# Another order of the first blocks in a two-layer graph kernel

### What is the reference?

```python
h = lorentz_linear(x, W, b, scale)
q = lorentz_linear(h, Wq, bq, scale_q)
k = lorentz_linear(h, Wk, bk, scale_k)
qm = concatenate([-q[:, :1], q[:, 1:]])
att = sigmoid((2 + 2 * (qm @ k.T)) / att_scale + att_bias)
support = (adj * att) @ h            # then each row divided by its Lorentz norm
x = layernorm(x + support / denorm)
# second layer
h_neigh = (adj @ x + x) / max(rowsum(adj) + 1, 1)
out = relu(concatenate([x, h_neigh]) @ W1 + b1)
x = layernorm(x + out / norm(out))

def lorentz_linear(x, W, b, scale):
    h = x @ W.T + b
    time = sigmoid(h[:, :1]) * exp(scale) + 1.1
    s = (time * time - 1) / sum(h[:, 1:] ** 2)
    return concatenate([time, h[:, 1:] * sqrt(s)])
```

### What does the change do?

It moves calls in the first steps of all four engines, and adds none. On TensorE block 0 is turned ahead of block 2's linear step, and block 1's turning and h's third turning go behind the first three score tiles. On ScalarE block 0's stack goes ahead of block 1's high part, the first three sigmoids ahead of block 1's stack, and h's third copy and block 2's high part ahead of the fourth sigmoid. On VectorE the constants go behind the first ratio, block 0's scaling ahead of block 1's ratio, three products ahead of the second query swap and block 2's scaling. On GpSimd block 0's low part goes ahead of block 1's power. `ratio_h` gets a wait for the exponentials that `constants` had waited for.

```diff
@@ TensorE
             linear_qk(1)
             turn_h(1)
             linear_h(2)
+            turn_qk(0)
             linear_qk(2)
-            turn_qk(0)
-            turn_qk(1)
-            turn_h(2)
             for s in range(BOTH):
...
                 if s == 0:
+                    turn_qk(1)
                     linear_qk(3)
+                    turn_h(2)
                 else:
                     support(s - 1)
@@ ScalarE
             square_h(2)
+            stack(0)
             high(1)
             square_qk(2)
-            stack(0)
+            attention(0, (0, 1, 2))
             stack(1)
+            rows_h(2)
             high(2)
-            for s in range(BOTH):
+            attention(0, (3,))
+            stack(2)
+            square_qk(3)
+            for s in range(1, BOTH):
...
-                if s == 0:
-                    square_qk(3)
@@ VectorE
             def ratio_h(n):
+                dve.wait_ge(m["exps_ready"], 1)
                 dve.wait_ge(m["sig_h_ready"], n + 1)
...
+            ratio_h(0)
             constants()
-            ratio_h(0)
             scale_h(0)
             ratio_h(1)
             scale_h(1)
             ratio_qk(0)
+            scale_qk(0)
             ratio_qk(1)
-            scale_qk(0)
+            ratio_h(2)
             scale_qk(1)
-            ratio_h(2)
             swap_queries(0)
+            scale_h(2)
             ratio_qk(2)
-            scale_h(2)
+            product(0, (0, 1, 2))
+            swap_queries(1)
             scale_qk(2)
-            swap_queries(1)
-            for s in range(BOTH):
+            product(0, (3,))
+            ratio_qk(3)
+            for s in range(1, BOTH):
...
-                if s == 0:
-                    ratio_qk(3)
@@ GpSimd
             factor_qk(0)
+            low(0)
             factor_qk(1)
-            low(0)
             factor_h(2)
```

### What did one profiled run look like?

How to read it: one execution, slowest core, us unless ns; L and a number is a source line. 1 busy time by engine, 2 the same in 40 slices (tenths; PEclk the granted TensorE clock), 3 DMA queues, 4 the chain that set the end, 5 groups by cost and what they waited for, 6 DMA issues and landing times.

```text
span 1464.1 us, 25163 instructions
## 1 busy us (share of the span) xinstructions
PE 1411.2 (96%) x9728; PEld 693.2 (47%) x9728; DVE 881.7 (60%) x1648; ACT 843.8 (58%) x1537; POOL 296.8 (20%) x648
## 2 busy tenths in 40 slices
PE   5999999999999999999999999999999999999993
PEld 4444345555454545444444444444444444444441
DVE  5788767666575756565555646455454554445477
ACT  3788877767675656464645546445454444444277
POOL 4333233303030303030210303003011030030057
PEclk9999999999999999999999999999999999999997
DMA  9555677879696969697876878678787787877793
GB/s 314 207 209 207 230 261 265 333 263 357 235 385 236 363 229 371 236 351 260 319 286 264 333 288 351 240 288 326 296 326 282 269 316 280 311 297 288 270 421 121
DMA packets 61998, 420.31 MB, mean 287 GB/s; under 512 B 7090, under 2 KB 11379, under 8 KB 11509
## 3 DMA queue, kind: packets, MB, share of 16 engines
q1 hardware_dynamic: 61878, 418.69, 74.9%
HBM read 416.57 MB, written 2.10 MB: 286 GB/s over the span
## 4 chain that ended last, share of the span: by engine, by line
PE 85%; issue 5%; DVE 5%; POOL 3%; ACT 1%; DMA 0%; POOLq 0%; SPq 0%; DVEq 0%; ACTq 0%
PE bank L395 28%; PE bank L423 14%; PE bank L409 14%; PE bank L333 14%; PE bank L336 14%; POOL relu_sums L1015 1%; POOL one_and_x L1022 1%; DVE product L708 1%; DVE h L853 1%; POOL degree L1009 1%; PE bank L435 1%; DVE neighbour_t L791 1%; ACT bank L598 0%; PE bank L454 0%; PE bank L447 0%
## 5 line engine op out<-in xcount | busy, mean ns | idle before, releaser
L598 ACT ACTIVATE bank<-bank,score_constants 128x512 f32<-128x512 f32 x1024 | 710.0, 750 | 533.2 <-PE bank L336 531.2
L708 DVE TENSOR_TENSOR product<-bank,adjacency_ring 128x512 f32<-128x512 f32 x1024 | 664.5, 688 | 266.7 <-ACT bank L598 265.0
L395 PE MATMUL bank<-product,h 128*64 128x512 f32 x2048 | 488.5, 592 | 0.0
L333 PE MATMUL bank<-q_stack,k_stack 128*64 128x512 f16 x2048 | 419.1, 382 | 11.4 <-DVE product L708 11.3
L336 PE MATMUL bank<-q_row_swapped,k_stack 128*64 128x512 f16 x2048 | 417.9, 380 | 0.0
L423 PE MATMUL bank<-adjacency_ring,one_and_x 128*64 128x512 f32 x1096 | 259.1, 592 | 0.0
L395 PEld LDWEIGHTS bank<-product,h 128*64 128x64 f32 x2048 | 168.9, 137 | 169.2 <-issue 136.2
L791 DVE TENSOR_TENSOR neighbour_t<-bank,neighbour_t 128x512 f32<-128x512 f32 x130 | 89.6, 691 | 263.9 <-PE bank L423 263.9
L409 PE MATMUL bank<-adjacency_ring,one_and_x 128*64 128x512 f32 x952 | 227.3, 592 | 0.0
L333 PEld LDWEIGHTS bank<-q_stack,k_stack 128*64 128x64 f16 x2048 | 141.2, 110 | 144.0 <-issue 52.9
L336 PEld LDWEIGHTS bank<-q_row_swapped,k_stack 128*64 128x64 f16 x2048 | 141.4, 110 | 110.6 <-issue 56.8
(11 more groups left out here) (131 smaller groups left out, 622.7 us busy)
## 6 DMA issues: line engine op xcount, KB each, us to landing
adjacency_ring<-adj_sq SPq DMA_DIRECT2D x393, 1024.0 KB, 6.9
x_of_row<-x_nat SPq DMA_DIRECT2D x16, 128.0 KB, 4.6
x<-product SPq DMA_DIRECT2D x16, 128.0 KB, 2.3
neighbour_t<-x_t SPq DMA_DIRECT2D x1, 1560.0 KB
neighbour_t<-x_t SPq DMA_DIRECT2D x2, 260.0 KB
w_rows_sb<-w_rows SPq DMA_DIRECT2D x1, 193.0 KB, 12.8
w_folded<-wqk_t SPq DMA_DIRECT2D x1, 32.5 KB
w_folded<-w_t SPq DMA_DIRECT2D x1, 16.2 KB
```

The costliest lines, as they stand in the source:

```text
L333: pe.matmul(to[o:o + D, :], kst[:, c + o:c + o + D], q1[:, i * S:(i + 1) * S], start=True, stop=False)
L395: mm = pe.matmul(sup_bank(s)[o:o + D, :], h[:, j * T + t, :], prod[s % 2][:, t, :], start=first and t < 2, stop=last and t >= 2)
L598: act.activation(of[:, :], of[:, :], ACT.Sigmoid, bias=cst[:, 6:7], scale=cst[:, 5:6]).then_inc(att_ready[t], 1)
L708: dve.tensor_tensor(prod[s % 2][:, t, :], score_bank(s, t)[:, :], ring[:, slot(n), t, :], ALU.mult)\
```

### What were the times without the change?

| what | us |
|---|---|
| median of 3 runs (lowest, highest) | 1465.68 (1463.6, 1466.54) |
| the profiled execution's own time, its span | 1465.93, 1464.1 |
| TensorE busy, VectorE, ScalarE, GpSimd | 1411.2, 881.7, 843.8, 296.8 |
| TensorE busy in 60 to 100, 100 to 200, 250 to 1400 us | 37.9, 92.0, 1150.0 |
| TensorE busy in 27 to 32, 38 to 44, 44 to 52 us | 1.0, 5.6, 5.5 |
| a power on GpSimd (`factor_h`, `factor_qk`) | 1.64 |
| `low` on GpSimd, `high` on ScalarE | 1.15, 0.63 |
| `scale_qk` on VectorE, its longest instruction | 0.68 |
| one product tile, one sigmoid tile (means) | 0.69, 0.75 |

### What did the forecast say?

Single chains through four engines bound the beginning, a nearly always busy TensorE the rest from about 60 us. Constants' loss and block 0's gain cancel, the scores' lead is lost, leaving 1 to 2 us late: 1466.8 us, range 1462.5 to 1470.5.

### Did it help?

Change in run time: +0.27%.

The changed kernel took 1470.24 us (median of 10 runs, 1468.45 to 1470.43) against 1466.19 us for the kernel before: ratio 1.0027, 95% interval 1.0019 to 1.0035. The slowest of 59 executions of the kernel before took 1466.93 us, the fastest of the changed kernel 1468.45.

What follows compares the result with a forecast made beforehand.

Steps and rivals of the forecast that it cites:

- the side: Whole kernel: slower by over 0.2% given 0.28, faster by over 0.2% 0.17, within 0.2% 0.55.
- the size: Whole kernel: forecast 1466.8 us, range 1462.5 to 1470.5.
- the constants would cost 0.8 us at the first scaling, and block 0's scaling give it back: Start: first scaling at 13.3 instead of 12.50 us; block 0's scaling returns about 0.75, block 0 turned at about 26.5.
- the first scores' lead would be lost behind them: First scores at 29.7 instead of 34.47 us, but second step's scores at about 45 instead of 40.38 us.
- 2.5 us late would become 1 to 2 us late: Linear step of 47.44 us comes near 50; waits and half-speed matmuls before, at 41 to 51 us, offset some.
- TensorE, being full from about 60 us, would carry the delay to the end: From about 60 us TensorE is nearly always busy, so the remaining 1 to 2 us late lasts to the end.
- The stronger case for faster: Early scores raise TensorE's clock some 5 us sooner; kernel ends near 1462 us, 3 to 4 us faster; over 0.2% faster: 0.17.

Runs made afterwards that it cites:

- the high part first: Changed kernel with block 2's high part put ahead of h's third copy on ScalarE: 1466.78 us against 1465.75 us for the kernel before, ratio 1.0012 (1.0003 to 1.0021).

### Why the prediction had the side right and the size too small

**The main cause.** The change starts the first scores 4.1 us earlier (30.39 instead of 34.47 us), but puts three products ahead of block 2's scaling, and h's turning and copy ahead of block 2's high part. TensorE then has two waits, 2.89 us before block 3's linear step and 2.23 us before block 2's turning, and it stays at 1.2 GHz until 49 us. The late chain and the low clock together cost 4 us. With the early scores undone, and with them the sigmoids, products, high part and scaling that had been moved for them, the kernel took 1465.3 us against 1470.24 for the change as a whole (1466.19 before). With the order left as changed and the two waits filled with unneeded matmuls it took 1466.98 us: about 3 of the 4 us are work at half speed (3.3 between the medians, 3.1 between the profiled spans, 2.7 by the distances to the kernel before run beside each). With TensorE at 2.4 GHz and block 2 turned 3.2 us late (42.09 instead of 38.85 us), 1.35 us of loss were left, 0.14%, interval 0.06 to 0.23%. Lateness of 2.1 us alone (the kernel before with only the high part behind h's copy) cost 0.08%, interval −0.01 to 0.17%, though four of its eleven executions took 1468.0 to 1468.5 us. An early turning with the next step at 1.2 GHz (high part first and h turned in the first wait, turned at 39.11 us) cost 0.03%, interval −0.06 to 0.12%.

**That the constants would cost 0.8 us at the first scaling, and block 0's scaling give it back: right.** The first scaling started at 13.20 instead of 12.50 us, and block 0 was turned at 26.53 instead of 26.59. With the constants put back alone everything up to block 2's turning came 0.69 us earlier, and the time was 1469.19 us.

**That the first scores' lead would be lost behind them, by which waits and when: right in kind, with each size a little short.** The prediction had the first scores at 29.7, a wait from 33.2 to 36.1, block 2's turning near 43 and the second step's scores at about 45 us. The trace has 30.39, a wait of 2.89 us up to 37.01, 43.77 and 46.48. The first scores came 0.7 us after the forecast; about 0.6 us of that, by an estimate from the rows, is a stretched instruction in VectorE's chain before them (below). Half of the 1.5 us by which the second step's scores missed their forecast is that same lateness. The other half is the clock: from block 2's turning to these scores the changed kernel needed 2.71 us at 1.2 GHz, the kernel before 1.53 at 2.4 GHz (38.85 to 40.38), and the prediction gave it 2. From the linear step to the turning it gave 6.9 us and the trace has 6.76, with h's chain at half speed, so that stretch was priced rightly, although the prediction names half speed only for the kernel before, from 47 to 51 us, and never asks what the level costs in the changed one.

**That 2.5 us late would become 1 to 2 us late: this is the step that failed.** The prediction had the linear step of 47.44 us come 2.5 us late, and let the waits and half-speed matmuls of the kernel before, at 41 to 51 us, pay part of that bill. The half-speed matmuls did at first: that step, block 4's, was 3.8 us late, and the second sum over h only 2.35 us (53.46 against 51.11 us), since it was now the changed kernel that ran at 2.4 GHz there. But TensorE was not what held that stretch in the changed kernel. VectorE's products of the third step started at 55.23 instead of 50.60 us, 4.6 us late, and TensorE stood 0.63 and 1.17 us for them; at the third sum over h it was 4.2 us late again (59.92 against 55.69). The timeline of VectorE in the changed kernel shows the two ends of that, and the one line behind it is the product of the kernel before:

```profile
52.26 0.69 DVE L711 TENSOR_TENSOR product<-bank,adjacency_ring 128x512 f32<-128x512 f32 x1 [0.69 <-ACT bank L598]
52.87 1.16 DVE L743 TENSOR_SCALAR degree<-degree,exp_scales 128x8 f32<-128x8 f32 x1
...
55.23 1.29 DVE L711 TENSOR_TENSOR product<-bank,adjacency_ring 128x512 f32<-128x512 f32 x2
```

```profile
50.60 1.45 DVE L708 TENSOR_TENSOR product<-bank,adjacency_ring 128x512 f32<-128x512 f32 x2
```

The last product of the second step belongs to a score tile that started 5.6 us late (50.84 instead of 45.24 us), and ends at 52.9 us; h's next ratio (from L743) fills VectorE until 55.2, and only then comes the first product of the third step, whose sigmoid had started at 53.21. TensorE, already at 2.4 GHz there, could not make up for it.

**That TensorE, being full from about 60 us, would carry the delay to the end: right.** Block 5's linear step was 4.24 us late at 62 us, and the spans 4.2 us apart; from 250 to 1400 us TensorE was busy 1149.96 us in both.

**The stronger case for faster, that the early scores raise the clock sooner: the opposite came.** TensorE had no long wait from 26.5 to 34.1 us, and yet was still at 1.2 GHz when the wait of 2.89 us came; it reached 2.4 GHz only at about 49 us, 11 us later than before. With both waits filled it came to 2.4 GHz within the filling (fourteen matmuls in 2.19 us from 34.09 us). The page "TensorE: Matmul & The Clock Gate" of the Trainium skill (Part 1, What's actually happening) says that the throttled state is the default and activity releases it; by that rule, filling a wait raises the clock, and the trace agrees.

**What stays open.** The moment of the rise differs between runs with the same order up to it: with the high part first, TensorE rose at about 40 us, right before block 2's turning, behind the same 2.89 us wait as in the changed kernel. So the waits do not by themselves settle when the clock rises, and how much of that kernel's 3.0 to 3.5 us came from the order and how much from the clock is not known. Executions of one kernel also fall into groups: the changed kernel's 10 into 3 at 1468.4 to 1468.8 us and 7 at 1470.1 to 1470.4, the kernel before's 59 into 16 at 1463.6 to 1464.1 and 43 at 1465.5 to 1466.9. Whether the moment of the rise parts them was not traced, and it makes a difference of 1 us between two medians a weak one.

### What carries over to other kernels?

Starting the first useful work of the main engine sooner gains nothing if what it displaces feeds the next steps: follow the displaced call to its last user, on every engine in whose order it stands, before counting the lead. When a reordering opens waits of 2 to 3 us on TensorE near the start, price the work behind them at both clock levels, and fill a wait with work that is ready anyway (here h's turning, which needed only a scaling that had ended 2.8 us before it). And a gain on one engine is given back only where that engine is the one that holds the stretch; look for the releaser of the next wait before subtracting it.

### What did the runs show of the hardware?

The column of the granted clock reads 1.00 for stretches in which the matmuls plainly run at 1.2 GHz: in the changed kernel for 34 to 38 us, where the linear step took 1.97 us (1.04 at 2.4 GHz), and for 38 to 44 us, with score pairs 0.43 us apart, while other runs, as the one with the high part first, report 0.50 for 27 to 32 us at the same spacing. The spacing or the length of equal matmuls told the level in every case. The page "TensorE: Matmul & The Clock Gate" of the Trainium skill (Part 1, Seeing it yourself) warns that the clock's trace events have been seen to be unreliable on trn2, and this case agrees.

A small instruction on VectorE that started beside the GpSimd subtraction of 128x512 (the low part) did not end before it. In the kernel before, a multiplication of 128x8 that otherwise takes 0.16 us ran from 25.36 to 26.47, the low part from 25.29 to 26.44. In the changed kernel VectorE's L743, otherwise 0.23 us, took 1.16 us from 52.87 us, the low part 1.15 us from 52.85:

```profile
25.51 0.90 DVE L770 TENSOR_SCALAR relu_sums<-relu_sums 128x8 f32<-128x8 f32 x1
...
25.23 1.15 POOL L1027 TENSOR_TENSOR one_and_x<-one_and_x 128x512 f16<-128x512 f32 x1 [1.74 <-ACT one_and_x L630]
52.85 1.15 POOL L1027 TENSOR_TENSOR one_and_x<-one_and_x 128x512 f16<-128x512 f32 x1 [2.88 <-ACT one_and_x L630]
```

The first line is most of the 0.7 us by which the first scores missed their forecast: L770 takes 0.17 us elsewhere in this kernel and 0.90 us here, in the ratio ahead of the power and scaling that the query swap needs. The power started at 26.96 us; without the stretch the low part, which ended at 26.38, would have been the last thing ahead of it, so the estimate is 0.6 us. Not every instruction of VectorE was held: in the kernel before a reduction over 128x504 (L765) took its usual 0.68 us from 30.51 us, beside a low part from 30.33 to 31.48. The page "SBUF — State Buffer" of the Trainium skill (SBUF: two separate sides) says that the two engines share one pair of ports under an exclusive lock held for a whole instruction, and that only some forms of VectorE instructions take it; the ends of these pairs, within 0.04 us of each other, agree with it.
